# 32-by-32 transposes on VectorE with plain regrouping transfers, three norm buffers each, and first-product stores issued by GpSimd

**Profile.** One profiled execution on the slowest core, in us unless ns is written; L12 is line 12 of the kernel. 1 busy time (PEld: TensorE's weight loads), 2 busy tenths in 40 slices (PEclk: granted clock), 3 DMA queues, 4 the chain that ended last, 5 costly groups with the idle time before them and its releaser, 6 DMA issues.

```text
span 2240.1 us, 31053 instructions; the slowest of 8 cores (2221.8 to 2240.1 us)
## 1 busy us (share of the span) xinstructions
PE 2115.9 (94%) x9664; PEld 947.1 (42%) x9664; DVE 1413.0 (63%) x2357; ACT 877.0 (39%) x1157; POOL 235.2 (10%) x164
## 2 busy tenths in 40 slices
PE   4998999999889899999999999999999999999998
PEld 2443434444334344444444444444444444444443
DVE  0565656666665777768677775566666665666664
ACT  1466666777655455545455444401001001001101
POOL 1000000000000010000000000022212212211210
PEclk9999999999999999999999999999999999999999
DMA  9656576676675465564646457744344334334332
GB/s 148 158 145 193 141 214 170 219 214 193 194 291 155 140 175 159 158 172 141 172 142 188 137 142 225 238 168 162 138 150 165 147 144 166 151 136 174 151 132 104
DMA packets 205824, 375.87 MB, mean 168 GB/s; under 512 B 75488, under 2 KB 143072, under 8 KB 197216
## 3 DMA queue, kind: packets, MB, share of 16 engines
q1 hardware_dynamic: 183376, 275.84, 37.7%
q0 software_dynamic: 13568, 64.49, 12.5%
q10 hardware_dynamic: 8720, 33.56, 3.8%
HBM read 222.86 MB, written 158.07 MB: 170 GB/s over the span
## 4 chain that ended last, share of the span: by engine, by line
PE 73%; DMA 11%; ACT 4%; DVE 4%; issue 4%; SPq 3%; DVEq 0%; ACTq 0%; POOL 0%; POOLq 0%
PE ps L278 9%; DMA xqs<-t 6%; PE ps L413 5%; PE ps L386 5%; PE ps L426 5%; PE ps L421 5%; PE ps L407 5%; PE ps L377 5%; PE ps L391 5%; PE ps L344 4%; PE ps L338 4%; PE ps L360 4%; PE ps L330 4%; PE ps L353 4%; PE ps L311 4%
## 5 line engine op out<-in xcount | busy, mean ns | idle before, releaser
L266 PE MATMUL ps<-wo,z 128*128 128x512 bf16 x960 | 218.8, 387 | 35.4 <-DVE r L493 27.6
L1078 POOL TENSOR_TENSOR r<-x1l,b2r 128x1024 f32<-128x1024 bf16 x64 | 166.8, 2627 | 717.5 <-DMA x1l<-x1s 579.7
L993 ACT ACTIVATE rsd<-mv,c_eps 128x2 f32<-128x2 f32 x31 | 9.2, 295 | 589.6 <-DVE mv L769 589.6
L278 PE MATMUL ps<-xb,wg 128*128 128x512 bf16 x960 | 227.5, 383 | 7.0 <-ACT sg L908 7.0
L987 ACT ACTIVATE snc<-ps,b1o 128x512 f32<-128x512 f32 x128 | 88.0, 687 | 209.1 <-PE ps L360 209.1
L266 PEld LDWEIGHTS ps<-wo,z 128*128 128x128 bf16 x960 | 93.1, 99 | 159.5 <-issue 56.1
L493 DVE SCALAR_TENSOR_TENSOR r<-ps,xt 128x512 f32<-128x512 f32 x128 | 87.9, 688 | 111.8 <-ACT t L890 97.0
L709 DVE TENSOR_TENSOR hqt<-ps,snb 128x512 f16<-128x512 f32 x128 | 88.2, 689 | 96.1 <-PE ps L344 96.1
L278 PEld LDWEIGHTS ps<-xb,wg 128*128 128x128 bf16 x960 | 94.5, 99 | 126.3 <-issue 18.2
L593 DVE TENSOR_TENSOR zt<-ps,sg 128x512 f32<-128x512 f32 x120 | 83.0, 692 | 102.7 <-PE ps L291 100.9
L344 PE MATMUL ps<-raw,w1w 128*128 128x512 f16 x512 | 132.7, 382 | 14.1 <-DVE hqt L721 14.0
(11 more groups left out here) (181 smaller groups left out, 3309.4 us busy)
## 6 DMA issues: line engine op xcount, KB each, us to landing
hqs<-hqt SPq DMA_DIRECT2D x128, 512.0 KB, 3.5
hr<-hqs SPq DMA_DIRECT2D x32, 2048.0 KB, 8.2
xt<-xtm SPq DMA_DIRECT2D x64, 512.0 KB, 5.4
out_d<-r ACTq DMA_DIRECT2D x31, 1024.0 KB, 4.7
xb<-xfm POOLq DMA_DIRECT2D x16, 1024.0 KB, 10.0
w1f<-w_d SPq DMA_DIRECT2D x16, 1024.0 KB, 6.8
x1s<-x1st SPq DMA_DIRECT2D x64, 256.0 KB, 5.4
xqs<-t SPq DMA_DIRECT2D x64, 256.0 KB, 5.1
```

The lines of the kernel that those rows point to most:

```text
L266: mm = E.matmul(ps[2 + (16 * u + 8 + j) % 3][:, :], zz[:, k, (j // 2) * 128:(j // 2 + 1) * 128], wo[:, k, (j % 2) * 512:(j % 2 + 1) * 512] ...
L278: mm = E.matmul(ps[5 + i % 3][:, :], wg[:, k, e * 128:(e + 1) * 128], x[:, k, :], start=(k == 0), stop=(k == DC - 1))
L1078: E.tensor_tensor(out=r2[n % 3][:, blk, :], in0=x1l[:, blk, :], in1=b2r[:], op=ALU.add).then_inc(sem["xi"], 1)
```

**Old kernel.**

| what | value |
|---|---|
| time, median of 3 (range) | 2256.23 us (2251.44 to 2329.19) |
| the profiled execution's time | 2241.62 us |
| its span on the slowest core | 2240.1 us |
| spans of the 8 cores | 2221.8 to 2240.1 us |
| busy: TensorE, VectorE, ScalarE, GpSimd | 94%, 63%, 39%, 10% |
| store of `hqs`, issue to landing, median (x128) | 3.5 us |
| transposing load of `raw`, issue to landing, median (x16) | 9.0 us |
| store of `xqs`, issue to landing, median (x64) | 5.1 us |
| store of `w2s` by GpSimd, issue to landing, median (x32) | 3.2 us |

**Computes.**

```python
def ssm(x, W_in, W_state, W_dt, b_dt, A_log, W_C, D, W_out):
    u, gate = split(x @ W_in.T, 2)
    b_t = u @ W_state.T
    dt = minimum(softplus(u @ W_dt.T + b_dt), 10.0)
    decay = clip(exp(-dt * (softplus(A_log) + 1e-4)), 0, 1)
    h_t = decay_t * h_{t-1} + (1 - decay_t) * b_t          # scan over the 4096 tokens
    return ((h @ W_C.T) * silu(gate) + x * D) @ W_out.T
def quant(x, frac): s = 2.0 ** frac; return clip(round(x * s), -128, 127) / s
def ffn(x, w1, b1, w2, b2):
    h = relu(quant(quant(x, 4) @ quant(w1, 6).T + quant(b1, 6), 4))
    return quant(h, 4) @ quant(w2, 6).T + quant(b2, 6)
x = layernorm(x + ssm(x))
x = layernorm(x + ffn(x))
```

**Modification.** Tokens are regrouped: a transposing transfer becomes a plain load of token-major rows, clipping by VectorE, the offset's subtraction by ScalarE, 32-by-32 transposes by VectorE (128 x 1024 each) and, per superblock, 16 plain transfers from `tt` back into `raw` in pieces of 512 bytes. Partition order of tokens changes with it, so `x1l` loads and output stores become four transfers of 32 partitions. The first superblock is rounded and transposed inside mixer tiles 2 and 3, goes out to `xq0` and is loaded whole. `x1st` and `t16` have three buffers up to block 55. ScalarE's squares come after the gate's SiLU. Stores of `hqs` are issued by GpSimd, which loads six of the `w1w` slots one step at a time.

```diff
+B3 = 4 * (NT - 2)
+def ring(b):
+    return (b % 3, b // 3) if b < B3 else (b % 2, (B3 + 2 - b % 2) // 3 + (b - B3) // 2)
+def stored(n, i):
+    return 16 * sum(1 for b in range(n) if ring(b)[0] == i)
+def storedq(n, i):
+    return 16 * sum(1 for b in range(8, n) if ring(b)[0] == i)
+def prior(b):
+    return max([c for c in range(b) if ring(c)[0] == ring(b)[0]], default=-1)
+def regrouped(s):
+    return 256 * ((s + 1) // 2)
...
# VectorE, mixer: first superblock
+            def round_block(b):
+                tb = t16[ring(b)[0]]
+                E.wait_ge(sem["t16v"], b + 1)
+                E.tensor_scalar(out=tb[:], in0=tb[:], scalar1=FOFF - 128.0, scalar2=FOFF + 127.0,
+                                op0=ALU.max, op1=ALU.min).then_inc(sem["rk0"], 1)
...
+                E.transpose(ht[b // 4][:, :, b % 4, :], tb.rearrange("p (f j) -> p f j", f=32)
+                            ).then_inc(sem["tp0"], 1)
...
+                    if v in (0, 1) and j in (3, 5, 7):
+                        round_block(4 * v + j // 2 - 1)
...
# VectorE, first product
+                    if n < NB and s + 1 < NS and g == (9 + i // 2 if s == 0 else 4 + i):
...
+                        E.wait_ge(sem["rs"], 8 * s + i + 1)
+                        E.transpose(ttg[(s + 1) % 2][:, :, i, :],
+                                    rawg[(s + 1) % 2][:, i, :].rearrange("p (f j) -> p f j", f=32)
+                                    ).then_inc(sem["tp"], 1)
...
+                    if n < NB and s1 < NS and n == (NG - 1 + i // 2 if s1 == 1 else NG * s1 - 2 + i // 2):
+                        rw, tw = raw[s1 % 2], tt[s1 % 2]
+                        E.wait_ge(sem[f"d_rg{s1 % 2}"], regrouped(s1))
...
# ScalarE, mixer and first product
-                        E.wait_ge(sem[f"d_xqs{b % 2}"], 16 * (b // 2))
-                        E.activation(out=t16[b % 2][:], in_=r1[b % 4][:], func=AF.Identity,
...
+                        if 0 <= prior(b) < 8:
+                            E.wait_ge(sem["tp0"], prior(b) + 1)
+                        elif prior(b) >= 8:
+                            E.wait_ge(sem[f"d_xqs{i}"], storedq(b, i))
+                        E.activation(out=t16[i][:], in_=r1[b % 4][:], func=AF.Identity,
...
+                    if n < NB and s + 1 < NS and g == (8 + c // 2 if s == 0 else 3 + c):
+                        E.wait_ge(sem["rk"], 8 * s + c + 1)
+                        E.activation(out=rawg[(s + 1) % 2][:, c, :], in_=rawg[(s + 1) % 2][:, c, :],
+                                     func=AF.Identity, bias=c_sub[:]).then_inc(sem["rs"], 1)
...
+                for q in range(4):
+                    E.dma_start(out=out_g[n // 4, n % 4, q], in_=r2[n % 3][q * 32:(q + 1) * 32]
+                                ).then_inc(sem[f"d_out{n % 3}"], 16)
...
# GpSimd
-            for g in (8, 9, 10, 11, 6, 7, 12, 13, 14, 15):
+            for g in (8, 9, 6, 7):
...
+            for n in range(NB + 1):
+                if n < 6:
...
+                    E.wait_ge(sem["p1"], n + 1)
+                    E.dma_start(out=w1w[10 + n].rearrange("p a k c -> p a (k c)"), in_=w1s[10 + n]
+                                ).then_inc(sem[f"d_w1r{10 + n}"], 16)
+                if n >= 1:
+                    s0, g0 = (n - 1) // NG, (n - 1) % NG
+                    E.wait_ge(sem["hqv"], n)
+                    E.dma_start(out=hqs[4 * s0:4 * s0 + 4, :, g0, :].rearrange("q p c -> p q c"),
+                                in_=hqt[(n - 1) % 3].rearrange("p q a c -> p q (a c)")
+                                ).then_inc(sem[f"d_hq{(n - 1) % 3}"], 16)
...
# SyncE
+                    if t in (3, 4):
+                        E.wait_ge(sem["tp0"], 4 * (t - 2))
+                        c0 = (m % 2) * 256 + (t - 3) * 128
+                        for q in range(4):
+                            E.dma_start(out=xq0[q * 32:(q + 1) * 32, m // 2, :, c0:c0 + 128],
+                                        in_=ht[t - 3][m * 32:(m + 1) * 32].rearrange(
+                                            "p (k q) g j -> p q k (g j)", q=4)[:, q]).then_inc(sem[f"d_xq0{t - 3}"], 16)
...
-                    for hf in range(2):
-                        E.dma_start_transpose(out=raw[0][:, hf], in_=xqs[hf * 512:(hf + 1) * 512, :]
-                                              ).then_inc(sem["d_raw0"], 16)
+                    E.dma_start(out=raw[0][:], in_=xq0[:]).then_inc(sem["d_raw0"], 16)
...
-                        E.dma_start_transpose(out=raw[(s + 1) % 2][:, hf], in_=xqs[r0:r0 + 512, :]
-                                              ).then_inc(sem[f"d_raw{(s + 1) % 2}"], 16)
+                    E.dma_start(out=rawg[(s + 1) % 2], in_=xqs[(s + 1) * 1024:(s + 2) * 1024, :]
+                                .rearrange("(g p) e -> p g e", p=128)).then_inc(sem[f"d_raw{(s + 1) % 2}"], 16)
+                if s + 1 < NS and g in ((13,) if s == 0 else (12, 13)):
+                    E.wait_ge(sem["tp"], 8 * (s + 1))
+                    for tb in (range(4) if s == 0 else (0, 1) if g == 12 else (2, 3)):
+                        for q in range(4):
+                            c0 = (tb % 2) * 256
+                            E.dma_start(out=raw[(s + 1) % 2][q * 32:(q + 1) * 32, tb // 2, :, c0:c0 + 256],
+                                        in_=ttg[(s + 1) % 2][tb * 32:(tb + 1) * 32].rearrange(
+                                            "p (k q) g j -> p q k (g j)", q=4)[:, q]
+                                        ).then_inc(sem[f"d_rg{(s + 1) % 2}"], 16)
```

More of the change, by code:

```diff
@@ L61, in build_nc @@
     CONST = 16512
-    W = CONST + 1280
+    W = CONST + 1312
     ACT0 = W + NG * SLOT
@@ L105, in build_nc @@
     wg = sb("wg", [128, DC, D], BF16, ACT0 + 16384)
-    r1 = [sb(f"r1_{i}", [128, D], F32, ACT0 + 32768 + i * 4096) for i in range(4)]
-    xt = [sb(f"xt{i}", [128, D], F32, ACT0 + 49152 + i * 4096) for i in range(3)]
-    zt = [sb(f"zt{i}", [128, TA], F32, ACT0 + 61440 + i * 2048) for i in range(2)]
+    r1 = [sb(f"r1_{i}", [128, D], F32, ACT0 + 49152 + i * 4096) for i in range(4)]
+    xt = [sb(f"xt{i}", [128, D], F32, ACT0 + 32768 + i * 4096) for i in range(3)]
+    zt = [sb(f"zt{i}", [128, TA], F32, ACT0 + 45056 + i * 2048) for i in range(2)]
     w1f = sb("w1f", [128, 4, 512], F32, ACT0 + 65536)
@@ L111, in build_nc @@
     w1o = sb("w1o", [128, 7, 512], F16, ACT0 + 77824)
-    x1st = [sb(f"x1st{i}", [128, D], BF16, ACT0 + 86016 + i * 2048) for i in range(2)]
-    t16 = [sb(f"t16_{i}", [128, D], F16, ACT0 + 90112 + i * 2048) for i in range(2)]
+    x1st = [sb(f"x1st{i}", [128, D], BF16, (ACT0 + 86016, ACT0 + 88064, SL + 30720)[i]) for i in range(3)]
+    t16 = [sb(f"t16_{i}", [128, D], F16, (ACT0 + 90112, ACT0 + 92160, SL + 32768)[i]) for i in range(3)]
     mT = sb("mT", [128, DC, 256], BF16, SL)
@@ L130, in build_nc @@
     assert W + 2 * SLOT + 16384 + 4096 <= SL
+    ht = [sb(f"ht{i}", [128, 32, 4, 32], F16, W + 26624 + i * 8192) for i in range(2)]
     raw = [sb(f"raw{i}", [128, 2, DC, TA], F16, ACT0 + i * 32768) for i in range(2)]
@@ L147, in build_nc @@
     b2r = sb("b2r", [128, D], BF16, ACT0 + 94208)
-    x1s_g = x1s.rearrange("(n b p) e -> n p b e", p=128, b=2)
-    out_g = out_d.rearrange("(n b p) e -> n p b e", p=128, b=2)
+    x1s_g = x1s.rearrange("(s b g t j) e -> s t g j b e", b=2, g=4, t=4, j=32)
+    out_g = out_d.rearrange("(s b g t j) e -> s t g j b e", b=2, g=4, t=4, j=32)
+    rawg = [r.rearrange("p a k c -> p (a k c)").rearrange("p (g e) -> p g e", g=8) for r in raw]
+    ttg = [r.rearrange("p a k c -> p (a k c)").rearrange("p (f g j) -> p f g j", f=32, g=8) for r in tt]
     def halves(bank):
@@ L301, in _ @@
                     X, Y, Z = ps[n % 2], ps[6 + n % 2], ps[5 - n % 2]
-                    if g == 0:
-                        E.wait_ge(sem["rq"], 4 * s + 1)
+                    if n == 0:
+                        E.wait_ge(sem["d_raw0"], 16)
+                    elif g == 0:
+                        E.wait_ge(sem[f"d_rg{s % 2}"], regrouped(s))
                     if s == 0 and g >= RES:
@@ L434, in _ @@
             E.memset(c_eps[:], EPS)
+            E.memset(c_sub[:], -FOFF)
             E.memset(c_off[:], FOFF).then_inc(sem["const"], 1)
@@ L460, in _ @@
             E.wait_ge(sem["nrate"], 1)
+            def round_block(b):
[3 more added lines that the diff above has]
+                                op0=ALU.max, op1=ALU.min).then_inc(sem["rk0"], 1)
+                E.wait_ge(sem["rk0"], b + 1)
+                E.tensor_scalar(out=tb[:], in0=tb[:], scalar1=FOFF, scalar2=None,
+                                op0=ALU.subtract, op1=ALU.bypass).then_inc(sem["rq0"], 1)
+                E.wait_ge(sem["rq0"], b + 1)
+                E.transpose(ht[b // 4][:, :, b % 4, :], tb.rearrange("p (f j) -> p f j", f=32)
+                            ).then_inc(sem["tp0"], 1)
             for t in range(-1, NT + 1):
@@ L522, in _ @@
                                 E.wait_ge(sem["d_w1s"], 16 * (g - RES))
+                            if g == 3:
```

(140 more changed lines are left out.)

28 lines of the change are left out of this document (15 added, 13 removed).

**Effect.** Slower: a run takes 5.8% more time than it did.

| | before | changed |
|---|---|---|
| time, median | 2258.35 us (2251.44 to 2329.19) | 2465.11 us (2384.14 to 2587.32) |
| ratio to the kernel before | | 1.0582 (95% interval 1.0521 to 1.0643) |
| span of the profiled execution | 2240.1 us | 2389.1 us |

The changed kernel is slower by 5.8%. The medians hold executions in the chip's slow state (2329.19 us before; 2539.54 and 2587.32 us changed), and the ratio leaves these out: it compares 2384.14 and 2390.69 us with 2251.44, 2256.23 and 2260.46 us.

The account below looks back on a forecast made before the run. TensorE was taken to bound every stage, leaving only its idle time to win: mixer 14, turn 7, first product 12, less 1 for the second product, 32 us off 2256 us, so 2224 us; range 2192 to 2254 us.

Parts of the forecast that it names:

- net 12 us: First product: at most 14 us won from earlier hqs stores, set against added transposes, subtractions and regrouping transfers; net 12 us.
- GpSimd's queue frees the stores: First product: hqs stores leave SyncE's held queue, where VectorE waits 42.1 us and TensorE 14.0 us; 14 us at most.
- Tight but should hold: First product: 16 transfers of 128 KB land within about three steps of 6.3 us, before the sums are formed.
- strongest way to a slower kernel: First product: regrouping 6 us late in seven superblocks, GpSimd's stores 1 us in half of 128 steps; 2330 us; over 2% slower 0.06.
- Mixer and turn: Mixer: 14 us from a third buffer, less first-superblock work; turn to first product: 7 of 17 us idle, transposing transfers and clipping gone.
- The 17 us taken for the third buffer: Mixer: one of two store landings per tile leaves the chain, winning 17 of TensorE's 23.8 us wait for VectorE.
- Second product: Last stage: unchanged but for split loads and stores; its last stores cost about 1 us more.

**Why the prediction was wrong.**

The prediction was 2224 us, 32 us faster; the change made the kernel 5.8% slower (2384.14 and 2390.69 us). The main cause is the place of one new operation in ScalarE's queue. In six superblocks (1,024 tokens, 16 steps each) ScalarE subtracts an offset in 8 of the 16 steps, ahead of two bank copies that TensorE needs, and this subtraction waits for a clip that VectorE does late in the same step. ScalarE waited 151.9 us there, TensorE 93.0 us behind it, and 40 of those 48 steps took 8.4 to 10.4 us instead of 6.0. With the subtraction moved behind these copies, and nothing else changed, the time fell by 98 us to 2289.45 us, and TensorE had no such wait left.

- **The step that failed: "net 12 us" for the first product.** It set 14 us to be won against 56 subtractions and 56 transposes, and charged 2 us for these and the regrouping transfers, without a price for the subtractions. Room on the engines was not what was short: VectorE was busy 613 us and ScalarE 448 us of 1010 us. The step left out what an operation blocks in its engine's queue while it waits there. The stage lost 196 us instead of winning 12 us.
- **"GpSimd's queue frees the stores": not at full pace, and at a price not seen.** VectorE's wait for the stores of `hqs`, the first product's results, fell from 42.1 to 21.6 us in the changed kernel, whose steps are long. With both orders mended (the subtraction behind the two copies, and on GpSimd's queue the transfers of the second product's weights ahead of the store of `hqs`) it was 36.7 us again. And GpSimd also stores the converted weights `w2s`, now behind a wait for the step's result. ScalarE waited 67.7 us for those stores and once 10.2 us for the first load of the weights, and TensorE 49.5 us behind both. With the order on GpSimd's queue mended alone the kernel took 2359.85 us, 28 us less.
- **The two waits hide each other.** The place of the subtraction mended alone gave 98 us, the order on GpSimd's queue alone 28 us, both together 163 us (2223.89 us). With only the subtraction moved, ScalarE's waits for `w2s` rose from 17 to 31: the slow steps had given the stores time to land.
- **"Tight but should hold" for the regrouping transfers: not at full pace.** In the changed kernel they cost VectorE 6.0 us; with the order on GpSimd's queue mended alone they cost 26.2 us, and with both orders mended they were late in six superblocks: 30.2 us of VectorE, and 21 us of TensorE behind it. This was one half of the prediction's strongest way to a slower kernel, at 6 us in each of seven superblocks; the runs show up to 6.4 us. The loss came by another way. The other half, GpSimd's stores late by 1 us in half of the steps, is not what cost the time either: the late stores were those of `w2s`, not of `hqs`.
- **Mixer and turn: right in mechanism, too small.** 14 us were forecast for the mixer and 7 us for its turn to the first product, together 21 us; 47 us came. With two buffers put back, 33 us of it went and TensorE's wait for VectorE's `r` came back at 26.5 us (1.6 us with three). The 17 us taken for the third buffer was the mis-sized term.
- **Second product: 1 us lost was forecast, none came.** 783.1 us after, 783.0 us before.

With both orders mended the kernel is 1.4% faster than before (ratio 0.9861, 0.9819 to 0.9902), close to the 2224 us predicted. That is a coincidence of sums: the mixer gives more than forecast, and the first product, at 842 us for 814 us before, still loses.

**What to carry to other kernels.**

Price an operation that moves to another engine by where it stands in that engine's queue: look up when its input is ready within the step, and which copies behind it the bottleneck is waiting for. Here moving the same 56 subtractions behind two copies gave back 98 us, and 136 us with the order on GpSimd's queue mended too (2359.85 to 2223.89 us). The same holds for a queue of transfers: a store that is ready early must not stand behind one that waits for the end of the step, and a mended wait can uncover the next one (98 and 28 us alone, 163 us together).

**What the runs showed of the hardware.**

The granted clock fell behind waits, and the loss was not only the idle time: TensorE's busy time in the first product rose by 75 us at a mean clock of 0.92. Two waits in the changed kernel and the matmuls behind them:

```profile
770.93 1.76 PE L397 MATMUL ps<-tt,w1w 128*128 128x512 f16 x4 [2.46 <-ACT snb L1017]
772.48 1.91 PE L350 MATMUL ps<-raw,w1w 128*128 128x512 f16 x4
774.18 1.18 PE L356 MATMUL ps<-raw,w1w 128*128 128x512 f16 x4
775.20 1.03 PE L367 MATMUL ps<-tt,w1w 128*128 128x512 f16 x4
...
788.76 1.02 PE L397 MATMUL ps<-tt,w1w 128*128 128x512 f16 x4 [2.32 <-ACT snb L1017]
789.62 1.03 PE L350 MATMUL ps<-raw,w1w 128*128 128x512 f16 x4
```

Behind the wait of 2.46 us, four matmuls took 1.91 us for 1.03 us, and the next four started 1.70 us later instead of 0.86 us: about the ratio of the two levels (1.2 and 2.4 GHz). Behind the wait of 2.32 us at 788.76 us there was no such fall. With both orders mended and most of these waits gone the clock was 0.98.

Part of the lower clock did not come with waits. The profiled core (core 4) of the changed kernel ran at 0.81 from 600 to 680 us, and from 600 to 620 us and from 640 to 660 us its TensorE was busy without a gap; core 0 had 0.92 to 0.97 there. From 596 to 1606 us core 4 was busy 862 us and core 0 849 us, so this is some 13 of the 75 us; why the two differ was not tested.

VectorE's 32-by-32 transpose of 128 x 1024 took 1.24 us, on average 155 ns for each 128 x 128 of it. The Trainium skill gives 311 ns for 128 x 128 bf16 (VectorE: DVE Perf Modes, The three transpose paths). No run here shows a single transpose of that size; for the eight in one instruction the measurement is half of the page's figure each, and it decides.

The 16 regrouping transfers of a superblock took 15.73 us to issue from SyncE:

```profile
822.73 15.73 SPq L1255 DMA_DIRECT2D raw<-tt  x16
```

The prediction had reckoned with the time that 2 MB take to land. Issuing alone, 0.98 us each, uses up most of the three steps of 6.0 us that the transfers have.
